# Retention scores and their mask earlier in a step, transposes later

### What is the reference?

```python
xn = _layernorm(x)
# retention, key_dim 8, head_dim 16
qk = jnp.einsum('bhsd,bhtd->bhst', qr, kr) * mask          # mask: causal, decayed
qk = qk / jnp.clip(jnp.abs(qk.sum(-1, keepdims=True)), 1.0, None)
out = jnp.einsum('bhst,bhtd->bhsd', qk, vr)
out = group_norm(out)
s = (silu(g) * out) @ Wo + bo
# attention and experts
scores = jnp.einsum('bshd,bthd->bhst', q, k) * scale
ctx = jnp.einsum('bhst,bthd->bshd', softmax(scores), v)
X = xn + ctx @ wo
combine = top2_weights(softmax(rmsnorm(X) @ router_w))
gate, up = h2 @ e_gate, h2 @ e_up                           # 8 experts and a shared one, 256 wide
eout = (silu(gate) * up) @ e_down
y = X + shared + sum_e(eout * combine)
x = x + s * silu(y)
```

### What was edited?

On TensorE the retention scores move from behind the second maxima pair of a step (half 0) to directly behind its first (half 1). The transposes of the head sums and of the router's weights move from in front of the score pair of half 1 to behind the maxima pair of half 0. On VectorE the retention mask moves from behind the second row maximum to behind the first, and the context work that reads the transposes moves behind the second row maximum. On ScalarE the copies out of the transposes move behind the exponentials of half 1. One wait (for the bank of the retention output) is added in step 8, and the table of bank uses follows the new order.

```diff
@@ bank_uses @@
-        if s % NT == 0 and (Bs if s == 0 else A or (Bs and s == NT)):
-            uses += [(f"T{(s // NT - 1) % 5}", 5)]
...
-        if Bs and s == CS + 1:
-            uses += [("wT", 5 if A else 3)]
...
+        if Bs and s == CS + 1 and not A:
+            uses += [("wT", 3)]
         if A and s < H:
             uses += [(f"mx{s}_1", 0), (f"mx{s}_0", 2 if i == 0 and s < ALONE else 0), (f"rs{s}", 5)]
+        if s % NT == 0 and (Bs if s == 0 else A or (Bs and s == NT)):
+            uses += [(f"T{(s // NT - 1) % 5}", 5)]
+        if Bs and s == CS + 1 and A:
+            uses += [("wT", 5)]
@@ TensorE, iteration @@
                         pe.wait_ge(*bank_read("av", i))
+                        if Bs:
+                            pe.wait_ge(*bank_read("sp", i))
...
                     if A and 0 < s < H:
                         max_scores(i, s, 1)
+                        ret_scores(i, s)
...
                     if has_unit:
                         gate(units, unit)
-                    if s % NT == 0 and (Bs if s == 0 else A or (Bs and s == NT)):
-                        sums_transposed(i, (s // NT - 1) % 5)
                     if A and s == 0:
                         pe.wait_ge(*bank_read("st2", i - 1))
                         max_scores(i, s, 1)
+                        ret_scores(i, s)
...
-                    if Bs and s == 10:
-                        combine(b)
...
                     if A and s < H:
                         max_scores(i, s, 0)
-                        ret_scores(i, s)
+                    if s % NT == 0 and (Bs if s == 0 else A or (Bs and s == NT)):
+                        sums_transposed(i, (s // NT - 1) % 5)
+                    if Bs and s == 10:
+                        combine(b)
                     if has_unit:
                         up(units, unit)
@@ VectorE, iteration @@
-                    if Bs and s == 0:
-                        context(i, b, 2)
...
                     if A and s < H:
                         row_max(i, s, 1)
-                    if Bs and s == 4:
-                        context(i, b, 3)
-                    if A and s == 12:
-                        context(i, i, 0)
-                    if A and s == 16:
-                        context(i, i, 1)
+                        ret_mask(i, s)
...
                     if A and s < H:
                         row_max(i, s, 0)
-                        ret_mask(i, s)
+                    if Bs and s == 0:
+                        context(i, b, 2)
+                    if Bs and s == 4:
+                        context(i, b, 3)
+                    if A and s == 12:
+                        context(i, i, 0)
+                    if A and s == 16:
+                        context(i, i, 1)
@@ ScalarE, iteration @@
-                    if Bs and s == 10:
-                        combine(i)
-                    if A and s in (4, 8, 12, 16):
-                        retention_sums(i, s // NT - 1, Bs)
...
                     if scores:
                         exps(i, of, m, 1)
+                    if A and s in (4, 8, 12, 16):
+                        retention_sums(i, s // NT - 1, Bs)
+                    if Bs and s == 10:
+                        combine(i)
```

### What did one profiled run look like?

How to read it: one execution, slowest core, us unless ns; L and a number is a source line. 1 busy time by engine, 2 the same in 40 slices (tenths; PEclk the granted TensorE clock), 3 DMA queues, 4 the chain that set the end, 5 groups by cost and what they waited for, 6 DMA issues and landing times.

```text
span 2293.9 us, 37819 instructions
## 1 busy us (share of the span) xinstructions
PE 2145.3 (94%) x14308; PEld 1216.8 (53%) x14308; DVE 1605.3 (70%) x2924; ACT 1018.6 (44%) x1650; POOL 806.6 (35%) x788
## 2 busy tenths in 40 slices
PE   3888999999999999999999999999999999999997
PEld 1535546465554646555464655546465554645544
DVE  5645768686776768778686867767687676867735
ACT  1243444444444444444444444444444444444442
POOL 1221233334433333443333344333433333333334
PEclk8576999999999999999999999999999999999999
DMA  6010030302103030210303022030211203021112
GB/s 176 2 55 17 21 100 19 96 23 77 46 26 98 20 96 23 64 59 26 97 22 96 23 62 61 25 91 25 78 43 52 71 21 91 23 76 44 28 38 56
DMA packets 94933, 124.25 MB, mean 54 GB/s; under 512 B 13984, under 2 KB 43424, under 8 KB 94752
## 3 DMA queue, kind: packets, MB, share of 16 engines
q1 hardware_dynamic: 76320, 88.26, 13.0%
q10 hardware_dynamic: 18432, 33.56, 5.3%
HBM read 82.71 MB, written 39.06 MB: 53 GB/s over the span
## 4 chain that ended last, share of the span: by engine, by line
PE 81%; DVE 9%; ACT 5%; issue 4%; POOL 1%; POOLq 0%; DVEq 0%; ACTq 0%; SPq 0%
PE psum L513 76%; PE psum L519 4%; ACT arena L1257 3%; DVE mx L978 2%; PE psum L666 2%; DVE hid L1083 1%; DVE rsc L939 1%; ACT hid L1331 1%; DVE hid L1089 0%; ACT rows_T L1244 0%; DVE Y L1095 0%; ACT ak_hi L1214 0%; ACT Os L1261 0%; DVE kd L922 0%; DVE ctxt L1003 0%
## 5 line engine op out<-in xcount | busy, mean ns | idle before, releaser
L978 DVE TENSOR_REDUCE mx<-psum 128x2 f32<-128x1024 f32 x512 | 625.4, 1222 | 245.5 <-PE psum L513 242.4
L1257 ACT ACTIVATE arena<-psum 128x1024 f32<-128x1024 f32 x512 | 524.6, 1025 | 566.3 <-PE psum L513 564.9
L1502 POOL TENSOR_TENSOR hid<-hid,wbc 128x512 f32<-128x512 f32 x256 | 338.8, 1326 | 629.2 <-DVE hid L1089 460.0
L1083 DVE SCALAR_TENSOR_TENSOR hid<-hid,psum 128x512 f32<-128x512 f32 x288 | 197.0, 684 | 185.8 <-ACT hid L1331 185.7
L513 PE MATMUL psum<-arena,vt 128*26 128x512 f32 x2048 | 287.4, 635 | 12.1 <-ACT arena L1257 12.1
L513 PE MATMUL psum<-hid,w_down 128*128 128x512 f32 x576 | 297.1, 597 | 1.2 <-POOL hid L1502 1.1
L1466 POOL TENSOR_TENSOR gn<-gn,neghalf 128x16 f32<-128x16 f32 x64 | 185.8, 2904 | 309.5 <-DVE gn L963 308.0
L513 PE MATMUL psum<-qd,krm 32*128 32x128 f32 x2048 | 291.3, 284 | 1.0 <-ACT Us L1280 1.0
L513 PEld LDWEIGHTS psum<-qd,krm 32*128 32x128 f32 x2048 | 277.6, 197 | 18.3 <-ACT Us L1280 8.2
L513 PE MATMUL psum<-akp,aqp 24*128 24x512 f32 x1024 | 264.7, 521 | 23.6 <-DVE mx L978 12.2
L513 PE MATMUL psum<-aqp,akp 26*128 26x512 f32 x1024 | 262.8, 508 | 11.3 <-ACT arena L1257 11.2
(11 more groups left out here) (179 smaller groups left out, 3026.4 us busy)
## 6 DMA issues: line engine op xcount, KB each, us to landing
wbc<-d_w ACTq DMA_DIRECT2D x128, 256.0 KB, 3.4
aqp<-d_aq SPq DMA_DIRECT2D x256, 48.0 KB
akp<-d_ak SPq DMA_DIRECT2D x256, 48.0 KB
d_aq<-aq_hi SPq DMA_DIRECT2D x32, 256.0 KB, 3.4
d_ak<-ak_hi SPq DMA_DIRECT2D x32, 256.0 KB, 3.9
x_in<-in_x SPq DMA_DIRECT2D x16, 256.0 KB, 3.6
d_aq<-aq_lo SPq DMA_DIRECT2D x16, 256.0 KB, 3.8
d_ak<-ak_lo SPq DMA_DIRECT2D x16, 256.0 KB, 3.9
```

The costliest lines, as they stand in the source:

```text
L978: v.tensor_reduce(mx[:, i, h:h + 2], pair(use, b), AX_X, ALU.max).then_inc(*read(use, b))
L1083: v.scalar_tensor_tensor(t, t, 1.0, bankof(f"ga{u}", b), ALU.add, ALU.mult).then_inc(*read(f"ga{u}", b))
L1257: a.activation(PT[:, k:k + 2, :], pair(use), ACT.Exp).then_inc(*read(use))
L1502: p.tensor_tensor(t, t, wbc[:, e % WB, :], ALU.mult).then_inc(hidw.sem, 1)
```

### What were the times without the change?

| what | value |
| --- | --- |
| time, median of three runs | 2296.01 us (2295.48 to 2303.68) |
| profiled execution's own time | 2295.74 us |
| its span | 2293.9 us |
| TensorE busy | 2145.3 us (94%) |
| VectorE busy | 1605.3 us (70%) |
| ScalarE busy | 1018.6 us (44%) |
| GpSimd busy | 806.6 us (35%) |
| granted TensorE clock, mean | 0.957 |
| row maxima (L978), one | 1222 ns, 512 times |
| exponentials (L1257), one | 1025 ns, 512 times |
| retention mask (L939), one | 681 ns, 256 times |

### What happened to the run time?

Change in run time: +0.37%.

The changed kernel takes 2305.07 us (median of 9 runs, 2300.75 to 2310.22), against 2296.01 us (2290.81 to 2303.68, 9 runs): a ratio of 1.0037, 95% interval [1.0023, 1.0051]. It is 9 us slower, by less than 0.5%.

The account below looks back on a forecast made before the run. The prediction took TensorE, busy 94% of the span, to bound the kernel where the change acts. 51 us lost and 35 us gained made it 16 us slower: 2312 us, range 2276 to 2345 us.

Parts of the forecast that it names:

- Up waits for VectorE's gate, in a shared bank, and the value product for the exponentials: Plain steps: gate and up share a bank; 0.2 to 0.3 us in each of seven steps an iteration, 25 us in 15.
- The wait for the copy of transposed maxima: Step after transposed maxima: retention scores need their bank before ScalarE's copy frees it; 0.4 us in three steps, 18 us.
- The step without a down product: Where down is missing, up's wait for VectorE's gate is 0.5 us, 8 us in all.
- The loss of 51 us: Sum of forecast losses: waits of up and value product, steps lacking down, the copy wait; the mask's delay has no size.
- The gain of 35 us: Less TensorE wait for exponentials and first row maximum (23.3 and 12.2 us), transposes no longer waiting for copies, overlapping retention scores.
- The mask ahead of gate delays gate after the router's VectorE work: On VectorE, the earlier mask was said to delay gate after the router's work; no separate size given.

### Why was the prediction right, and where its sizes were off?

The prediction said slower, by 16 us, at 2312 us; the kernel came out 9 us slower, at 2305.07 us. The ratio of 1.0037 lies within 0.5%, to which the prediction gave 0.24; it gave 0.48 to slower by more. The mechanism of the loss was right. That the sum came out within 7 us is in part luck, since most of the gain was somewhere else than forecast.

**The main cause.** In the changed kernel the retention scores stand ahead of the expert gate and of the second score pair and start both of them about 0.9 us later in a plain step. Two chains hang on them: gate, tanh, VectorE's gate, up; and score pair, exponentials, value product. Both then end after TensorE has run out of other work, and a plain step takes 6.12 us instead of 5.85 us. With the retention scores behind the gate product and the down product behind the second score pair, neither chain is waited for: plain steps took 5.83 us and the kernel 2279.83 us, though the transposes stood as late as in the change. Iterations 2 to 14 took 21.8 us less in that order than in the changed kernel.

**Up waits for VectorE's gate, in a shared bank, and the value product for the exponentials, 0.2 to 0.3 us a step together.** Right: 0.27 us. With only the down product moved behind the second score pair a plain step took 6.00 to 6.02 us, so about 0.1 us was the exponentials' and 0.17 us up's wait. The forecast had 0.1 us or a little more for up, since it put 2.29 us from gate's start to the end of VectorE's gate; its own rows give 2.40 us (1135.16 to 1137.56), as it left out 0.11 us between gate's last matmul and tanh. With the scores behind the gate product alone the up wait vanished, but the step grew to 6.52 us. Of the 0.67 us above the 5.85 us of before, 0.29 us are the wait for exponentials, since the score pair came still later, and 0.39 us are longer distances between matmuls of TensorE in that order, without a wait.

**The wait for the copy of transposed maxima, 0.4 us in three steps.** Right where it was measured: the retention scores of step 13 started 0.38 us late. With the scores behind the gate product step 13 was no longer than a plain step.

**The step without a down product, 0.5 us.** Too small: step 9 lost 1.13 us, of which the wait for the copy is 0.38 us; the other 0.75 us goes with the wait of up for VectorE's gate, 0.63 us there.

**The loss of 51 us.** About right in size: the steps that lost sum to 4.1 us in an iteration at full clock, which is 61 us in 15 iterations. The forecast treated all iterations alike at full clock. By the net loss of 2.0 us each, iterations 2 to 14 would have lost 25.6 us; they lost 19.5 us, because stretches at the lower granted clock cost the kernel before 21.6 us there and the changed one 15.5 us. In the last iterations, where the clock falls in step 10 of both, it costs that step 2.64 us before and 1.08 us after, and both kernels take 136.5 us.

**The gain of 35 us.** The gains were there, but not where the forecast put them. It took the 23.3 us of waits for exponentials to stand at the score pair; only 11.2 us did, and 12.1 us stood at the value product. The whole did not shrink (24.2 us after), since the part at the value product rose to 22.5 us. The wait for row maxima fell only from 12.2 to 8.9 us. An iteration at full clock gains 2.1 us, half of it in steps 15 to 19, and this comes with the late transposes and context work: there up had waited 1.20 us for VectorE's gate in step 16. With the transposes, the context work and the copies at their old places that wait was back, and those steps took 40.60 us, not 39.25 us. And 14.1 us were gained in iterations 0 and 1, which the forecast did not look at. Of these, 7.7 us lie in the first eight steps of iteration 0, where the retention sums had waited for the mask (1.34 us in one step, 0.50 us in one after the change). That is the term that was mis-sized most: without the 14.1 us the span would have grown by 22 us instead of 7.9 us.

**The mask ahead of gate delays gate after the router's VectorE work.** No: with the mask back behind the second row maximum step 9, which follows that work, stayed at 6.58 us, and plain steps at 6.12 us. The prediction missed why the mask must be early at all: transposes share a bank with the retention scores and wait for the mask. With the mask back the kernel took 2568.47 us. TensorE waited 196.5 us for the mask in it, 159.2 us of this with transposes and the rest with retention sums.

**What stays open.** No run kept the clock from falling, so the share of the 9 us that hangs on it is read from the windows, not tested. Nor were the 14.1 us of iterations 0 and 1 taken apart by a run: 7.7 us lie at the same clock in both kernels, and the other 6.4 us may owe something to the clock.

### What carries over to other kernels?

When work is moved ahead on a busy engine, everything behind it starts later by its length; look for each chain through other engines that starts there, and compare its end with the time at which its consumer is reached. Several such chains can end together, so mending one shows little: here a plain step took 6.12 us, one repair alone gave 6.52 us, the other alone 6.0 us, and both gave 5.83 us. And a shared bank ties moves together: with early scores, the kernel took 2411.22 us without the late transposes, 2568.47 us without the early mask, and 2305.07 us with both.

### What did the runs show of the hardware?

A wait of TensorE can cost more than its length. In step 10 before, TensorE first waits 0.53 us for the router's weights and then 0.70 us for the first row maximum, in every iteration from 2 to 14. In iteration 2 the step takes 7.08 us at a granted clock of 1.00; in iteration 12 the same matmuls take 9.72 us at 0.70, since behind the second wait the clock falls from 2.4 to 1.2 GHz for a while. No run shows why it falls in one iteration and not in another. So here iterations of different orders came to the same length: 133.49 and 135.46 us at full clock, 136.54 and 136.52 us where it fell.

Row groups overlap with what stands next to them. With the score pair directly behind the retention scores, the trace shows a score matmul starting among them (1198.98, five of eight retention matmuls from 1198.42 ahead of it); with the down product in that place all eight ran ahead of it alone. What stands beside them also has a price: from the first retention matmul to the next instruction were 0.98 us with a score pair ahead and up behind (1137.26 to 1138.24), and 1.08 us with gate ahead and down behind (1250.16 to 1251.24), in neither case with a wait for another engine.
